# A three-layer graph network on one core: rounds of the two relational layers written out, pair steps spread over ten slots, 112 counted tiles for 96, 16-node windows for tiles below the 512th

## The edit

- Seven rounds' worth of tiles (112) are counted in place of 96, so each relational layer has 42 rounds of gathers in place of 43. A batch takes 15 slots (8 build, 6 sums), and its adds into `ACC` are spread over the 8 slots after it.
- The fast path of `rgcn_loop` is written out: no loops, and all positions are constants there.
- Each pair's steps are spread over 3 (layer 1) or 10 (layer 2) consecutive slots, and the last stage has three blocks, so there are 24 stages in place of 25.
- `ACC` is zeroed in pieces by VectorE in the steps of layer 2, no longer by GpSimd.
- Gathered tiles below the 512th use windows of 16 nodes: one-hots 64 wide, `SS` copies 256 wide, products 64 wide, adds 16 wide.
- An integer scratch area moves into `ARENA`.

```diff
+SLIM = 16
+SLIM_TILES = 512
-HEAD_BODIES = 6
+HEAD_BODIES = 7
-PHASES = ((3, 12, 4, HEAD_TILES // 2), (2, 16, 3, 0))
-BATCH_ROUNDS = 5
-BUILD_SLOTS = 11
-SUM_SLOTS = 7
+PHASES = ((4, 8, 2, 96), (3, 12, 4, 48), (2, 16, 3, 0))
+BATCH_SLOTS = 15
+BUILD_SLOTS = 8
+SUM_SLOTS = 6
+ADD_SLOTS = 8
+LAST_ADD_SLOTS = 4
+LAST = PAIRS - 2
+STAGES = LAST + 1
+LAST_BLOCKS = NODE_STS - LAST * PAIR
+def span_of(k):
+    return SLIM if HEAD_TILES + k * ST_TILES < SLIM_TILES else TWIN
...
 # rgcn_loop, fast path
+            def due(slot):
+                for q in range(STAGES):
+                    tick = slot - ((FIRST_STAGE + q) * BODY + 1)
+                    if 0 <= tick < ticks:
+                        stages(tick, q, pair_of(q), FIRST_STAGE + q, PAIR if q < LAST else LAST_BLOCKS,
+                               SWAP < q < LAST)
...
-                for width, batch, count, tile in PHASES:
-                    with e.Fori(0, count) as m:
-                        for rr in range(BATCH_ROUNDS):
-                            i = m * BATCH_ROUNDS + (begin + rr)
...
+                for i in range(ROUNDS):
+                    at = body(i, True)
+                    for s in range(BODY):
+                        at(s)
+                        if head is not None:
+                            head(i * BODY + s)
+                        due(i * BODY + s)
+                for slot in range(end, end + 2):
+                    due(slot)
                 after(ROUNDS, True)
-                with e.Fori(ROUNDS - FIRST_STAGE, PAIRS) as q:
-                    for s in range(BODY):
-                        stages(s, q, q)
+                for slot in range(end + 2, end + 2 + ticks):
+                    due(slot)
...
 # GpSimd
-            pool.wait_ge(ht_ready[1], PAIRS)
-            pool.wait_ge(h_add[1], HEAD_TILES)
-            nc.gpsimd.memset(ACC[:, 0, :], 0.0).then_inc(s_zero[0], 1)
-            pool.wait_ge(s_sum, TAIL)
-            nc.gpsimd.memset(ACC[:, 1, 0:TAIL * PAIR_COLS], 0.0).then_inc(s_zero[1], 1)
-            pool.wait_ge(s_sum, PAIRS)
-            nc.gpsimd.memset(ACC[:, 1, TAIL * PAIR_COLS:NODES], 0.0).then_inc(s_zero[1], 1)
             gathers(2, table_y)
...
 # VectorE, table_2_stages (steps at ticks 2, 4, 6, 9; before: slots 1 and 3 of one round)
+                if tick == 4:
+                    scale_and_shift(1, q, b * PAIR, blocks)
+                if tick == 6 and ready < GEN_BODIES:
+                    end = b * PAIR_COLS + blocks * P if q < LAST else NODES
+                    nc.vector.memset(ACC[:, 1, b * PAIR_COLS:end], 0.0).then_inc(s_zero, 1)
+                    if late:
+                        nc.vector.memset(ACC[:, 0, ds((q - (SWAP + 1)) * ZERO_COLS, ZERO_COLS)], 0.0
+                                         ).then_inc(s_zero, 1)
...
 # VectorE, body
-                        cols = R * TWIN if fast else R * WINDOW
+                        cols = R * span_of(k) if fast else R * WINDOW
 # VectorE, head
-                    if slot == BATCH_SLOTS - 1:
-                        v.wait_ge(h_pr[n], m + 1)
-                        v.wait_ge(add_done[n], k + 3)
-                        for a in range(batch):
+                        k = slot - start - BATCH_SLOTS
+                        slots = ADD_SLOTS if m + 1 < BATCHES else LAST_ADD_SLOTS
+                        if 0 <= k < slots:
+                            add_head(share(k, slots, batch), slot, m, width, tile, done)
...
 # ScalarE, body
-                        nc.scalar.activation(SS[:, s % 2, :], PS[:, B_OUT + s % 2, :], ACT.Copy).then_inc(ss_ev[n], 1)
+                        wide = ST_TILES * R * span_of(k) if fast else R * WINDOW
+                        nc.scalar.activation(SS[:, s % 2, 0:wide], PS[:, B_OUT + s % 2, 0:wide], ACT.Copy
+                                             ).then_inc(ss_ev[n], 1)
...
 # TensorE, body and product
-                                last = nc.tensor.matmul(PS[:, B_OUT + s % 2, j * P:(j + 1) * P], rows,
-                                                        OH[:, s % 2, j, :], start=True, stop=True)
+                                wide = R * span_of(k)
+                                last = nc.tensor.matmul(PS[:, B_OUT + s % 2, j * wide:(j + 1) * wide], rows,
+                                                        OH[:, s % 2, j, 0:wide], start=True, stop=True)
```

More of the change, by code:

```diff
@@ L95, with batches, share, pair_of @@
 IOTAS = HI * R * PHASES[0][0]
+def batches():
+    m, done = 0, 0
+    for width, batch, turns, tile in PHASES:
+        for turn in range(turns):
+            yield m, m * BATCH_SLOTS, width, batch, tile + turn * batch, done
+            m, done = m + 1, done + batch
+BATCHES = sum(turns for _, _, turns, _ in PHASES)
+assert BATCHES * BATCH_SLOTS + LAST_ADD_SLOTS <= (FIRST_STAGE + SWAP) * BODY
+assert FIRST_STAGE + LAST == ROUNDS
+def share(k, slots, count):
+    return range(k * count // slots, (k + 1) * count // slots)
+def span_of(k):
+    return SLIM if HEAD_TILES + k * ST_TILES < SLIM_TILES else TWIN
+def pair_of(q):
+    return q + 1 if q < SWAP else q if q > SWAP else 0
 FAST_TILES = FAST_STS * ST_TILES
@@ L104, in build @@
     table_h = [nc.dram_tensor(f"table_h{n}", [rows, F], f32).ap()
-               for n, rows in enumerate((NODES, PAIRS * PAIR_COLS))]
-    table_y = nc.dram_tensor("table_y", [PAIRS * PAIR_COLS, F], f32).ap()
+               for n, rows in enumerate((NODES, NODE_STS * P))]
+    table_y = nc.dram_tensor("table_y", [NODE_STS * P, F], f32).ap()
     basis_t = nc.dram_tensor("basis_t", [NBAS, ALL_TILES * P], f32).ap()
@@ L285, in build @@
         s_sum = sem("sums_taken")
-        s_zero = [sem(f"sums_zeroed{h}") for h in range(2)]
+        s_zero = sem("sums_zeroed")
         r_mm = [sem(f"root_product{n}") for n in range(3)]
@@ L377, in rounds_of, with rgcn_loop, stage @@
             return e.value_load(NBR[0:1, 2:3], min_val=ROUNDS, max_val=GEN_BODIES)
-        def rgcn_loop(e, nb, body, stages, after, head=None, first=None):
-            def slots(i, fast, stage=None):
-                at = body(i, fast)
-                for s in range(BODY):
-                    at(s)
-                    if stage is not None:
-                        stages(s, *stage)
+        def rgcn_loop(e, nb, body, stages, ticks, after, head=None, first=None):
+            def stage(q, b, late, blocks=PAIR):
+                for tick in range(ticks):
+                    stages(tick, q, b, GEN_BODIES, blocks, late)
+            def due(slot):
[4 more added lines that the diff above has]
+                               SWAP < q < LAST)
             with e.If(nb > FAST_BODIES):
@@ L392, in rgcn_loop @@
                 with e.Fori(0, GEN_BODIES) as i:
-                    slots(i, False)
+                    at = body(i, False)
+                    for s in range(BODY):
+                        at(s)
                 after(GEN_BODIES, False)
                 with e.Fori(0, SWAP) as q:
[L396 to L401, removed]
-                        stages(s, q, q)
+                    stage(q, q + 1, False)
+                stage(SWAP, 0, False)
+                with e.Fori(SWAP + 1, LAST) as q:
+                    stage(q, q, True)
+                stage(LAST, LAST, False, LAST_BLOCKS)
                 settle(e)
@@ L406, in rgcn_loop @@
                     first(True)
-                begin, tiles, batches = 0, 0, 0
-                for width, batch, count, tile in PHASES:
-                    with e.Fori(0, count) as m:
-                        for rr in range(BATCH_ROUNDS):
-                            i = m * BATCH_ROUNDS + (begin + rr)
[L412 to L427, removed]
+                end = ROUNDS * BODY
+                for i in range(ROUNDS):
+                    at = body(i, True)
+                    for s in range(BODY):
+                        at(s)
+                        if head is not None:
[3 more added lines that the diff above has]
+                    due(slot)
                 after(ROUNDS, True)
-                with e.Fori(ROUNDS - FIRST_STAGE, PAIRS) as q:
-                    for s in range(BODY):
-                        stages(s, q, q)
+                for slot in range(end + 2, end + 2 + ticks):
+                    due(slot)
                 settle(e)
@@ L524, in _ @@
                     sp.dma_start(X[:, :, :], x_v).then_inc(s_x2, 16)
-            for q in range(PAIRS):
+            for q in range(LAST):
                 sp.wait_ge(t_ev[2], q + 2)
@@ L717, in _ @@
             link(nc.vector.memset(THR[:, 1:2], float(NODES)))
[L718 to L721, removed]
+            link(nc.vector.memset(THR[0:HEAD_TILES // SPAN_TILES, 1:2], float(PAIR_COLS - PHASES[0][0])))
+            link(nc.vector.memset(THR[0:SLIM_TILES // SPAN_TILES, 0:1], float(SLIM)))
+            for width, batch, turns, tile in PHASES:
+                link(nc.vector.memset(THR[0:(tile + batch * turns) // SPAN_TILES, 0:1], float(width)))
```

(153 more changed lines are left out.)

192 lines of the change are left out of this document (68 added, 124 removed).

## What the kernel has to compute

```python
dst = minimum((6250 * uniform(100000) ** 2.0).astype(int32), 49999)   # then sorted
h = maximum(_layernorm(x), 0.0)
# relational layer, twice (relu between):
xj = x[src]
for r in range(4):
    mask = (edge_type == r).astype(x.dtype)[:, None]
    m = m + mask * (xj @ W[r])
m = m * edge_weight[:, None]
out = segment_sum(m, dst, num_segments=n) + x @ root + bias
x = x + h2
h = maximum(_layernorm(x), 0.0)
# third layer: rows y[src] times a small network of edge_attr_10, summed by dst, then two linear maps
x = x + _L1_gnn_ref(h, src, dst, ...)
```

## Where the time went without the edit

| | before |
|---|---|
| median of 3 runs | 2875.01 us |
| profiled execution, its own time / its span | 2870.17 us / 2868.4 us |
| mean granted TensorE clock | 0.901 |
| TensorE busy (weight loads) | 2221.4 us, 77% (1824.5 us, 64%) |
| VectorE busy | 1683.1 us, 59% |
| ScalarE busy | 901.9 us, 31% |
| GpSimd busy | 2067.3 us, 72% |
| gathers in the two relational layers / in the third | 1376 / 784 |

### Profiler output for the unedited kernel

One profiled execution on the slowest core, in us unless ns is written; L12 is line 12 of the kernel. 1 busy time (PEld: TensorE's weight loads), 2 busy tenths in 40 slices (PEclk: granted clock), 3 DMA queues, 4 the chain that ended last, 5 costly groups with the idle time before them and its releaser, 6 DMA issues.

```text
span 2868.4 us, 54769 instructions
## 1 busy us (share of the span) xinstructions
PE 2221.4 (77%) x13558; PEld 1824.5 (64%) x13558; DVE 1683.1 (59%) x5821; ACT 901.9 (31%) x2568; POOL 2067.3 (72%) x2183
## 2 busy tenths in 40 slices
PE   2877778687766776877767766498898898999997
PEld 1666657676655565666756765366676666667676
DVE  6554455455433444554565644567777777777776
ACT  4222222132111221222332322234444444444443
POOL 3777777777776677777766777477777777777775
PEclk9998998999977889999998977779989989999998
DMA  8222222222242222222222222122222222222223
GB/s 224 60 53 53 52 53 57 59 60 59 60 107 52 52 53 53 53 53 52 61 54 54 54 59 58 29 56 57 56 57 57 56 57 57 57 56 57 56 57 85
DMA packets 112448, 176.16 MB, mean 61 GB/s; under 512 B 39210, under 2 KB 73080, under 8 KB 112234
## 3 DMA queue, kind: packets, MB, share of 16 engines
q0 software_dynamic: 70032, 145.37, 20.1%
q1 hardware_dynamic: 42282, 29.47, 3.6%
HBM read 161.52 MB, written 17.26 MB: 62 GB/s over the span
## 4 chain that ended last, share of the span: by engine, by line
POOL 29%; issue 27%; PE 24%; DVE 7%; DMA 6%; DVEq 3%; ACT 3%; ACTq 0%; POOLq 0%; SPq 0%
POOL GT L625 29%; PE PS L1453 6%; PE PS L1324 5%; PE PS L1342 4%; DMA GT<-table_y,STAGE 3%; PE PS L1366 2%; DMA GT<-table_h,STAGE 2%; DVE ACC L883 2%; PE PS L1419 2%; PE PS L1424 2%; DVE ACC L959 1%; DVEq L878 1%; DVE OH L933 1%; DVEq L863 1%; PE PS L1305 1%
## 5 line engine op out<-in xcount | busy, mean ns | idle before, releaser
L625 POOL DMA_INDIRECT GT<-table_h,STAGE x1376 | 1307.2, 950 | 481.6 <-issue 413.2
L625 POOL DMA_INDIRECT GT<-table_y,STAGE x784 | 739.9, 944 | 249.3 <-issue 225.8
L1342 PE MATMUL PS<-OH,GT 128*128 128x128 f32 x2752 | 573.5, 317 | 307.1 <-DMA GT<-table_h,STAGE 204.3
L1342 PEld LDWEIGHTS PS<-OH,GT 128*128 128x128 f32 x2752 | 437.5, 211 | 412.3 <-DMA GT<-table_h,STAGE 269.7
L883 DVE TENSOR_TENSOR ACC<-ACC,PS 128x32 f32 x1392 | 262.2, 188 | 605.8 <-PE PS L1324 411.8
L1162 ACT ACTIVATE SS<-PS 128x512 f32<-128x512 f32 x344 | 205.4, 597 | 1258.7 <-PE PS L1342 1258.7
L1453 PE MATMUL PS<-OH,ARENA 128*128 128x128 f32 x3136 | 449.7, 303 | 93.3 <-DVE ARENA L1013 93.3
L1453 PEld LDWEIGHTS PS<-OH,ARENA 128*128 128x128 f32 x3136 | 416.2, 214 | 119.6 <-DVE ARENA L1013 118.7
L1324 PE MATMUL PS<-SS,WREL 128*128 128x128 f32 x2768 | 430.1, 305 | 27.2 <-DVE ACC L883 24.3
L933 DVE TENSOR_SCALAR OH<-IOTA,V 128x128 f32<-128x128 f32 x1376 | 393.6, 359 | 51.2 <-issue 43.8
L1324 PEld LDWEIGHTS PS<-SS,WREL 128*128 128x128 f32 x2768 | 388.1, 217 | 44.3 <-DVE ACC L883 37.6
(11 more groups left out here) (141 smaller groups left out, 1784.3 us busy)
## 6 DMA issues: line engine op xcount, KB each, us to landing
GT<-table_h,STAGE POOLq DMA_INDIRECT x1376
GT<-table_y,STAGE POOLq DMA_INDIRECT x784
basis_t<-in_basis SPq DMA_DIRECT2D x1, 4000.0 KB
ARENA<-basis_t SPq DMA_DIRECT2D x200, 20.0 KB
table_h<-ACC SPq DMA_DIRECT2D x25, 128.0 KB
table_y<-TB SPq DMA_DIRECT2D x25, 128.0 KB, 1.8
out_x<-X SPq DMA_DIRECT2D x1, 2944.0 KB
X<-in_x SPq DMA_DIRECT2D x3, 768.0 KB, 11.6
```

The lines of the kernel that those rows point to most:

```text
L625: pool.indirect_dma_start(out=GT[:, s * ST_TILES + j, :], out_offset=None, in_=table, in_offset=IDX(ap=STAGE[:, s, j:j + 1], axis=0)).then ...
L1342: last = nc.tensor.matmul(PS[:, B_OUT + s % 2, j * P:(j + 1) * P], rows, OH[:, s % 2, j, :], start=True, stop=True)
```

## A guess before measuring

Gathers, one per 1.25 us, were taken to bound all three layers. Savings of 40 + 15 + 22 + 1 = 78 us gave 2797 us, with 3 us put back 2800 us; range 2778 to 2832 us, 8 times in 10.

## Measured

Run time went down by 3.0%.

| | before | after |
|---|---|---|
| median | 2874.16 us (2870.46 to 2879.03, 4 runs) | 2787.74 us (2785.85 to 2789.81, 4 runs) |
| ratio after/before | | 0.9698, 95% interval 0.9682 to 0.9715 |
| profiled execution's span | 2868.4 us | 2786.6 us |
| granted TensorE clock, mean | 0.901 | 0.897 |
| gathers: layers 1 and 2 / layer 3 | 1376 / 784 | 1344 / 784 |

A forecast was written before the change was run, and what follows sets the result against it.

The forecast's parts named there:

- Twice 16 gathers at 1.25 us is 40 us.: Layers 1 and 2: each relational layer loses one round of 16 gathers, saving 40 us together.
- The 3 us put back for denser counting: Counting with 16 tiles in 15 slots for 16 in 20: 3 us added back to the forecast time.
- Spread steps, spread adds, constant positions and slimmer tiles win back 15 us in layer 2.: Layer 2, where pair steps overlap counting and gathers fall behind, about 24 us over the layer: 15 us won back.
- Narrower products alone are worth almost nothing.: Gathered tiles: narrower one-hots, copies and products shorten work mostly hidden behind the gathers; alone worth almost nothing.
- The seam after layer 2 gives 22 us: 9.9 us of a stalled VectorE, some 9 us of a leftover pair, part of the backlog.: 46 us between layer 2's last gather and the next: VectorE's stall, one leftover pair's chain and some backlog go, saving 22 us.
- The seam after layer 1 gives 1 us.: Gap between the gathers of layers 1 and 2, 15.4 us: 1 us saved.
- The way to the other side, denser counting and straight-line code that push the engines past 5 us a slot,: Layers 1 and 2: 84 slots each 0.7 us over the gathers' pace, 118 us lost, 2915 us; slower by over 0.3%: 0.05.

## Review

### Why the prediction came out right, and where its terms were off

The main cause, in one sentence: GpSimd issues one gather per 1.25 us through nearly the whole kernel, before and after, and of the 81.8 us by which the span got shorter 40 us are 32 gathers less and the other 42 us are, net, time in which GpSimd waited. With only 96 tiles counted, the rest of the change in place, the kernel took 2830.0 us for 2787.7: 42.2 us for one counted round in each of two layers.

- *"Twice 16 gathers at 1.25 us is 40 us."* Held, as said. The 3 us put back for denser counting are there too, but not from where it was looked for: the first 40 gathers of layer 1 exceed 1.25 us each by 12.2 us in all, for 9.0 before, and with the batches of width 4 left out it is 8.5 us. The batches of 16 tiles in 15 slots cost nothing that shows.
- *"Spread steps, spread adds, constant positions and slimmer tiles win back 15 us in layer 2."* The profile shows 18.4 us, so the term was sized a fifth too small. It was lumped, and the runs take only a part of it apart: with each pair's steps packed into four slots again the kernel took 2802.4 us and layer 2's gathers lost 9.2 us; with a batch's adds in one slot alone 2789.6 us, no loss there; with windows of 32 alone 2790.5 us; with all three undone 2806.9 us, and 18.0 us lost in its slowest execution. Of the three, the spread steps do the main part. The loops written out were not undone, and the trace of the kernel before points at them, as is shown below.
- *"Narrower products alone are worth almost nothing."* Held: with windows of 32 put back the kernel took 2.7 us more. A gathered product of 64 columns takes 298 ns, where one of 128 took 317 before.
- *"The seam after layer 2 gives 22 us: 9.9 us of a stalled VectorE, some 9 us of a leftover pair, part of the backlog."* The seam gave 22.1 us. In the traces layer 2's last adds end 26.1 us after its last gather before and 12.2 us after it now (13.9 us, with the 9.9 us step in it), and from there until the last table rows are copied out it is 18.3 us before, two pairs that finish 9.2 us apart, and 9.8 us now, one stage of three blocks (8.5 us). With GpSimd zeroing again a 10.2 us step returned and the kernel took 2797.9 us, but the seam grew by 5.7 us only: at that place VectorE waits 3.78 us for ScalarE in the changed kernel anyway, as ScalarE waits for the products of the last gathers. So the stall's 9.9 us is not what the move of the zeroing is worth by itself in the changed kernel. No run put the leftover pair back; its part, and the backlog's, were read from the two traces and not tried. The Trainium skill, page "SBUF — State Buffer", section "Who interferes with whom", says that a `tensor_scalar` can enter a mode that uses the pair of ports VectorE shares with GpSimd, and that whoever issues first has the pair for its whole instruction while the other blocks; a VectorE instruction with two SBUF inputs contends with a GpSimd instruction that reads SBUF, and not with one that only writes it. The trace agrees: three TENSOR_TENSORs took 0.15 to 0.16 us during GpSimd's memset, the TENSOR_SCALAR behind them 10.21 us. That instruction was held through two memsets in a row (5.66 and 5.02 us), not only through the one during which it began.
- *"The seam after layer 1 gives 1 us."* This term was mis-sized: 3.7 us (16.4 to 12.7). One stage fewer stands behind the last round; with the steps packed the seam was 14.5 us, but kernels whose edit did not touch it had 13.0 to 13.9 us, so how much the spreading gave is not settled.
- *The way to the other side, denser counting and straight-line code that push the engines past 5 us a slot,* did not come: from 1400 to 1600 us TensorE is busy 84 to 86% and the gathers go at 80 in 100 us.

The forecast saved 75 us in all; the spans of the profiled executions save 81.8 (3.4 us more in layer 2, 2.7 in the first seam, 0.7 in small parts), and the medians 86.4. The last 4.6 us lie between a profiled execution and a median and are not accounted for by the traces. What stays open is how much of the pace lost in layer 2 before, some 6 to 10 us by the estimate from the typical execution with all three undone, was due to the loops. In the trace of the kernel before VectorE sits 2.88 us in "issue", waiting for nothing that the profile shows, between the last adds of a batch and its next one-hots, where the loop jumps back. TensorE waits 8.88 us for these one-hots, ScalarE's copy of indices behind it comes late, and so do the gathers:

```profile
1450.71 1.06 DVE L959 TENSOR_TENSOR ACC<-ACC,PS 128x2 f32 x4 [0.53 <-DVE ACC L959]
1451.80 0.42 DVE L913 TENSOR_TENSOR X<-X,PS 128x256 f32 x1
1455.10 1.21 DVE L933 TENSOR_SCALAR OH<-IOTA,V 128x128 f32<-128x128 f32 x4 [2.88 <-issue]
1456.44 1.22 PE L1342 MATMUL PS<-OH,GT 128*128 128x128 f32 x4 [8.88 <-DVE OH L933]
1463.63 0.94 POOL L625 DMA_INDIRECT GT<-table_h,STAGE  x1 [3.62 <-ACT STAGE L1131]
...
1574.22 0.94 POOL L625 DMA_INDIRECT GT<-table_h,STAGE  x1 [7.10 <-ACT STAGE L1131]
```

(L959 are the adds of a batch, L933 builds one-hots, L1342 multiplies gathered rows.) The same sequence, with 2.88 us of issue and 8.79 us of TensorE waiting, stands ahead of the gather at 1574.22. Ten such pauses of VectorE, 2.9 to 3.8 us each, stand in the two layers, each at an end of a batch where the loop jumps back and none at an end where it doesn't. After eight of them no gather was late; the two others are those beside the pair steps of layer 2, and the 40 gathers around each of these lost 7.1 and 11.3 us. After the last batch, with the adds and the pair steps but no jump, it was 2.3 us. That speaks for a larger share of the loops than the estimate, but no run put the loops back. With adds in one slot alone, steps spread and no loops, TensorE once waited 7.16 us for one-hots and no gather was late; with packed steps, adds in one slot and wide windows but no loops, no such wait from 1400 to 1600 us reached 1.5 us. So packing the steps costs 14.6 us in the changed kernel, but that this was the main part of the loss before is not shown.

### What to carry to other kernels

Where one engine issues at a fixed pace, cut the time by its starts: count times pace, plus the gaps, adds up to the span to within a few microseconds, and only what changes one of the two is worth anything. A consumer at 73% busy can still hold the producer up when its steps wait on other engines within one slot, or when the engine that feeds it pauses at the wrong moment; give such steps a slot between them before making any of them shorter.

### What the runs showed of the hardware

- A gather now and then takes 1.1 to 1.34 us in place of 0.94. In the changed kernel 22 of layers 1 and 2 took over 1.1 us, in the kernel before 12; apart from the very first gather of each, all of them (21 and 11) overlap the wide TENSOR_SCALAR of VectorE that builds `HOT_KEY`, as here. Most of the some 200 gathers that overlap one are not delayed:

```profile
919.96 1.22 POOL L656 DMA_INDIRECT GT<-table_h,STAGE  x1 [0.30 <-issue]
920.08 0.17 DVE L911 TENSOR_TENSOR ACC<-ACC,PS 128x16 f32 x1 [0.15 <-DVE ACC L911]
920.17 0.28 DVE L993 TENSOR_SCALAR HLO<-IOTA,HLOW 128x128 f32<-128x128 f32 x1
920.37 0.68 DVE L994 TENSOR_SCALAR HOT_KEY<-IOTA,HKEY,V 128x784 f32<-128x784 f32 x1
```

  The mean gather of the two layers goes from 950 to 953 ns, 4 us in all 1344. That the wide operation is what delays the gather was read from the overlap and not tried.
- Straight-line code for 42 rounds cost nothing that shows: the gathers kept 1.25 us, while the instruction queues (q8 and q14) carried 1.26 and 0.61 MB for 0.44 and 0.88 before.
- Wider products went with a higher granted clock. With windows of 32 in place of 16 for the tiles below the 512th it was 0.933 to 0.938 over four executions, for 0.892 to 0.904; from 200 to 500 us, where all gathered tiles are below the 512th, 0.99 for 0.88. The kernel's time differed by 2.7 us.
